# First depth of Q and K projected straight into its rows; maxima 9 units ahead; four activation buffers

### Which function is being tuned?

```python
qkv = einsum('bse,ef->bsf', x, w_qkv)                  # x: (4, 1024, 128)
scores = einsum('bhsd,bhtd->bhst', q, k) / sqrt(8)     # 16 heads
out = softmax(scores) @ v;  a = out @ w_out
x = layernorm(x + a)
weights, indices = top_k(softmax(x @ router_w.T), 2)   # 8 experts
h = silu(x @ gate_e) * (x @ up_e);  y_e = h @ w2_e     # 256 inner channels
x = layernorm(x + sum of the 2 chosen weight_e * y_e)
```

### What was edited?

The weights' columns are reordered so that the first 32 of Q and of K are those of depth 0, four slots of 8 dimensions. They are spread on VectorE to 128 columns (`w_rows_sb`), so that one product puts every term of depth 0 in its row; ScalarE (times -1 on the rows that want the high part, rounded) and VectorE (an add) leave the high or low part there. Only depths 1 to 3 are laid by DMA, from late projections (`LATE`) interleaved with the first maxima. The first two pairs of heads both lie at depth 0. `AHEAD` goes from 10 to 9, the first turn of maxima from 2 units behind to 1, the idle products before the loop go away and those within it start at n = -3. The rounding of the experts' weights moves into the attention loop. In the feed-forward stage there are four buffers of activations for two, the shares are multiplied two steps behind, and the second group's norm, router and shares move one to three steps later.

```diff
...
-ROW_GROUPS = [(0, 1), (1, 2), (2, 4)]
-AHEAD = 10
-TURN_AFTER = 2
-IDLE_FIRST, IDLE_STEP, IDLE_MORE = 32, 6, 3
+SIGNS = 4
+ROW_GROUPS = [(1, 2), (2, 4)]
+AHEAD = 9
+TURN_AFTER = 1
+IDLE_STEP, IDLE_MORE = 6, 3
+IDLE_FROM = -3
...
+SILUS = 4
+SLAG = 2
...
-    return 2 * (quad % 2), 2 * (quad // 2) + odd
+    return (0, 2, 2, 0)[pair % 4], pair // 2
...
+    depths = [(0, 1), *ROW_GROUPS]
+    return [head_at[at, slot] * D + d for first, last in depths for slot in range(SLOTS) for d in range(D) for at in range(first, last)]
...
+LATE = [("q", 0), ("k", 0), ("k", 1), ("v", 0), ("v", 1)]
+LATE_PARTS = 3
...
+        FIRST = [(QX[:, 0, :], psO[:, :], 0, 0), (KX[:, 0, 0:BANK], psM[:, :], 1, 0), (KX[:, 0, BANK:S], wide[1][:, 0:BANK], 1, 1)]
...
-            sp.dma_start(wqkv_sb[:, E:2 * E], w_qkv[:, E:2 * E]).then_inc(wqkv_in[1], 16)
             sp.dma_start(xT_sb[:, 0:BANK], xT[:, 0:BANK]).then_inc(x_in[0], 16)
-            sp.dma_start(wqkv_sb[:, 0:E], w_qkv[:, 0:E]).then_inc(wqkv_in[0], 16)
+            sp.wait_ge(qk_in, 16)
+            sp.wait_ge(x_in[0], 16)
             sp.dma_start(xT_sb[:, BANK:S], xT[:, BANK:S]).then_inc(x_in[1], 16)
-            sp.dma_start(wqkv_sb[:, 2 * E:3 * E], w_qkv[:, 2 * E:3 * E]).then_inc(wqkv_in[2], 16)
-            sp.dma_start(head_rows_sb[:, :], head_rows).then_inc(head_rows_in, 16)
+            sp.dma_start(w_v_sb[:, :], w_qkv[:, 2 * E:3 * E]).then_inc(v_in, 16)
...
             for i in range(len(ROW_GROUPS)):
+                for t in Q_TERMS:
+                    lay_q(sp, i, t)
                 for t in K_TERMS:
                     lay_k(sp, i, t)
-                if i > 0:
-                    for t in Q_TERMS:
-                        lay_q(sp, i, t)
...
-                if pg < NX - WBUF:
-                    e = WBUF + pg
+                if 3 <= pg < 3 + NX - WBUF:
+                    e = WBUF + pg - 3
...
+            def low_part(i):
+                pool.wait_ge(part_high, i + 1)
+                pool.wait_ge(late_read, i + 1)
+                nc.gpsimd.tensor_tensor(parts_of(i, 1), late_x[:, i, :], parts_of(i, 0).bitcast(F32), ALU.subtract).then_inc(part_low, 1)
...
+            def project_late(j):
+                kind, half = LATE[j]
+                if late_bank(j) is psM:
+                    take_misc(late_read, j + 1)
+                else:
+                    pe.wait_ge(*((late_read, j - 1) if j > 1 else (first_laid, 1)))
+                if kind == "v":
+                    pe.wait_ge(v_in, 16)
+                    pe.wait_ge(x_in[half], 16)
+                    tiles = KEY_TILES // 2
+                    for u in range(tiles):
+                        token = (half * tiles + u) * P
+                        last = nc.tensor.matmul(late_bank(j)[:, u * P:(u + 1) * P], xT_sb[:, token:token + P], w_v_sb[:, :], start=True, stop=True)
+                else:
+                    last = nc.tensor.matmul(late_bank(j)[:, :], w_qk_sb[:, 0 if kind == "q" else 1, :],
+                                            xT_sb[:, half * BANK:(half + 1) * BANK], start=True, stop=True)
+                last.then_inc(late_projected, 1)
...
-            pe.wait_ge(zero_ready, 1)
-            pe.wait_ge(part_low, 3)
-            idle_products(IDLE_FIRST, psO[:, 0:G])
             for n in range(-AHEAD, ENTRIES + LAG):
                 if 0 <= n < ENTRIES:
                     score(n)
                 if n + AHEAD < ENTRIES:
                     score_max(n + AHEAD)
-                if n < LAG:
+                if n + AHEAD < len(LATE):
+                    project_late(n + AHEAD)
+                if n == IDLE_FROM:
+                    pe.wait_ge(zero_ready, 1)
+                    pe.wait_ge(late_read, len(LATE))
+                if IDLE_FROM <= n < LAG:
                     idle_products(IDLE_STEP, psO[:, 0:G])
...
-                if f == 4:
+                if f == 5:
                     turn_x1(1)
                 if f < STEPS:
                     up(f)
-                if f == 4:
+                if f == 6:
                     route(1)
                 if f == 1:
                     project_out(1)
                 if f >= DLAG:
                     down(f - DLAG)
-                if f == 6:
+                if f == NX:
...
+            act.dma_start(w_qk_sb[:, :, :].rearrange("p k c -> p (k c)"), w_qkv[:, 0:2 * E]).then_inc(qk_in, 16)
+            act.dma_start(signs_sb[:, :], head_rows).then_inc(signs_in, 16)
+            act.wait_ge(zero_ready, 1)
+            nc.scalar.activation(unread[:, :], zero_sb[:, 0:1], ACT.Identity)
...
+            def lift_first(i):
+                if i == 0:
+                    act.wait_ge(signs_in, 16)
                 act.wait_ge(projected, i + 1)
-                nc.scalar.copy(parts[:, 0, :], source).then_inc(part_high, 1)
-            def keep_v(half):
-                tiles = KEY_TILES // 2
-                act.wait_ge(v_projected, (half + 1) * tiles)
-                act.wait_ge(vx_ready, 1)
-                nc.scalar.copy(VX[:, half * tiles:(half + 1) * tiles, :, 0:D],
-                               wide[1][:, half * BANK:(half + 1) * BANK].rearrange("p (u h d) -> p u h d", u=tiles, d=D)).then_inc(v_kept, 1)
+                scale, bias = signs("q" if i == 0 else "k")
+                nc.scalar.activation(lift[:, i, :], FIRST[i][1], ACT.Identity, scale=scale, bias=bias).then_inc(lifted, 1)
...
+            def read_late(j):
+                kind, half = LATE[j]
+                act.wait_ge(late_projected, j + 1)
+                if kind == "v":
+                    tiles = KEY_TILES // 2
+                    act.wait_ge(vx_ready, 1)
+                    nc.scalar.copy(VX[:, half * tiles:(half + 1) * tiles, :, 0:D],
+                                   late_bank(j)[:, :].rearrange("p (u h d) -> p u h d", u=tiles, d=D)).then_inc(late_read, 1)
+                else:
+                    nc.scalar.copy(parts_of(j, 0), late_bank(j)[:, :]).then_inc(part_high, 1)
+                    nc.scalar.copy(late_x[:, j, :], late_bank(j)[:, :]).then_inc(late_read, 1)
...
-            for e in range(4):
-                high_weights(e)
...
-                if n % 4 == 2 and n > 0 and 4 + n // 4 < NX:
-                    high_weights(4 + n // 4)
+                if n + AHEAD < len(LATE):
+                    read_late(n + AHEAD)
+                if n % 4 == 2 and n > 0 and n // 4 < NX:
+                    high_weights(n // 4)
...
-                need(act, h_done, f - 1)
-                nc.scalar.activation(silu_sb[:, f % 2].rearrange("p b t -> p (b t)"), psB[f % 2][:, 0:BANK], ACT.Silu).then_inc(silu_done, 1)
+                need(act, h_done, f - SILUS + 1)
+                nc.scalar.activation(silu_sb[:, f % SILUS].rearrange("p b t -> p (b t)"), psB[f % 2][:, 0:BANK], ACT.Silu).then_inc(silu_done, 1)
...
+            nc.vector.memset(w_rows_sb[:, :, :], 0.0).then_inc(weights_cleared, 1)
+            def lay_first(i):
+                rows, source, _, _ = FIRST[i]
+                dve.wait_ge(lifted, i + 1)
+                nc.vector.tensor_tensor(rows, source, lift[:, i, :].bitcast(F32), ALU.add).then_inc(first_laid, 1)
+            nc.vector.memset(QX[:, 1:DEPTH, :].rearrange("p a t -> p (a t)").bitcast(F32), 0.0).then_inc(q_cleared, 1)
+            dve.wait_ge(weights_cleared, 1)
+            dve.wait_ge(qk_in, 16)
+            for which in range(2):
+                rows = w_rows_sb[:, which, :].rearrange("p (s r) -> p s r", r=STRIDE)
+                done = nc.vector.tensor_copy(rows[:, :, 0:TERMS], w_qk_sb[:, which, 0:SLOTS * D].unsqueeze(2).to_broadcast([P, SLOTS * D, TERMS]))
+            done.then_inc(rows_spread, 1)
+            for i in range(2):
+                lay_first(i)
...
+                    if m == 0:
+                        lay_first(2)
...
             for f in range(STEPS):
                 up_times(f)
                 if f == 1:
-                    inverse_root(1)
-                    norm1(1)
-                if f == 3:
-                    rank_logits(1)
-                    mark_taken(1)
-                if f == 4:
-                    share(1)
-                if f == NX + 1:
-                    share_times(NX)
-                if f != NX:
-                    share_times(f)
-                if f == 0:
                     residual(1)
                     for t in range(GT):
                         residual_statistics(1, t)
                     moments(1)
                     add_eps(1)
+                if f == 3:
+                    inverse_root(1)
+                    norm1(1)
+                if f == 6:
+                    rank_logits(1)
+                    mark_taken(1)
+                if f == 7:
+                    share(1)
+                if f >= SLAG:
+                    share_times(f - SLAG)
                 if f == NX + 5:
                     statistics2(0)
+            for f in range(STEPS - SLAG, STEPS):
+                share_times(f)
...
```

(94 more changed lines are left out.)

15 lines of the change are left out of this document (4 added, 11 removed).

### Where does the old version spend its time?

How to read it: one execution, slowest core, us unless ns; L and a number is a source line. 1 busy time by engine, 2 the same in 40 slices (tenths; PEclk the granted TensorE clock), 3 DMA queues, 4 the chain that set the end, 5 groups by cost and what they waited for, 6 DMA issues and landing times.

```text
span 168.9 us, 4463 instructions; the slowest of 8 cores (164.6 to 168.9 us)
## 1 busy us (share of the span) xinstructions
PE 153.0 (91%) x1874; PEld 106.9 (63%) x1874; DVE 120.5 (71%) x215; ACT 96.1 (57%) x142; POOL 24.3 (14%) x36
## 2 busy tenths in 40 slices
PE   0896699999999999999999999999995999999950
PEld 0275355666666565565665666666794999999930
DVE  4130569988899999999999899905148994766733
ACT  3155000378889887788788867999741852232100
POOL 8949300020332000000000000110001100000001
PEclk9999879999999999999999999999999999999997
DMA  4798970232130000000000000000230005100000
GB/s 95 208 295 210 202 173 1 94 98 56 41 94 6 0 4 2 4 0 4 4 0 4 0 4 0 4 6 0 99 155 0 2 6 189 60 0 4 0 31 31
DMA packets 6675, 9.25 MB, mean 55 GB/s; under 512 B 1104, under 2 KB 4016, under 8 KB 6656
## 3 DMA queue, kind: packets, MB, share of 16 engines
q1 hardware_dynamic: 6560, 8.77, 18.4%
q0 software_dynamic: 96, 0.20, 0.5%
HBM read 6.30 MB, written 0.28 MB: 39 GB/s over the span
## 4 chain that ended last, share of the span: by engine, by line
PE 71%; DMA 10%; issue 7%; DVE 5%; ACT 3%; POOL 2%; SPq 1%; POOLq 0%; DVEq 0%; ACTq 0%
PE psO L475 19%; PE wide L457 13%; PE wide L438 11%; PE psO L411 7%; PE wide L607 5%; DMA QX<-q_parts 3%; DMA share_in<-share_scratch 3%; PE wide L573 3%; PE wide L575 3%; PE wide L574 3%; DMA xT_sb<-xT 3%; ACT probs L660 2%; PE psM L491 2%; PE psM L497 2%; PE wide L398 1%
## 5 line engine op out<-in xcount | busy, mean ns | idle before, releaser
L766 DVE TENSOR_REDUCE maxima<-wide 128x2 f32<-128x1024 f32 x64 | 77.5, 1221 | 14.2 <-PE wide L438 13.0
L660 ACT ACTIVATE probs<-wide 128x1024 f32<-128x1024 f32 x64 | 65.6, 1026 | 17.1 <-PE wide L457 15.8
L475 PE MATMUL psO<-probs,VX 128*32 128x128 f32 x1024 | 41.0, 279 | 0.3
L438 PE MATMUL wide<-KX,QX 32*128 32x512 f32 x128 | 31.7, 491 | 3.2 <-DMA QX<-q_parts 2.9
L475 PEld LDWEIGHTS psO<-probs,VX 128*32 128x32 f32 x1024 | 24.2, 109 | 13.2 <-issue 10.5
L457 PE MATMUL wide<-QX,KX 32*128 32x256 f32 x256 | 32.1, 328 | 0.0
L457 PEld LDWEIGHTS wide<-QX,KX 32*128 32x128 f32 x256 | 18.9, 183 | 11.0 <-issue 9.1
L573 PE MATMUL wide<-x1T_hi,w_hi 128*128 128x256 f32 x64 | 20.4, 319 | 1.9 <-DVE silu_sb L912 1.9
L728 ACT ACTIVATE silu_sb<-wide 128x512 f32<-128x512 f32 x16 | 9.6, 599 | 19.9 <-PE wide L575 12.2
L575 PE MATMUL wide<-x1T_hi,w_lo 128*128 128x256 f32 x64 | 18.0, 281 | 0.0
L574 PE MATMUL wide<-x1T_lo,w_hi 128*128 128x256 f32 x64 | 18.0, 281 | 0.0
(11 more groups left out here) (92 smaller groups left out, 107.1 us busy)
## 6 DMA issues: line engine op xcount, KB each, us to landing
w_in<-w SPq DMA_DIRECT2D x8, 256.0 KB, 3.7
share_in<-share_scratch SPq DMA_DIRECT2D x2, 768.0 KB, 5.3
w_sb<-w SPq DMA_DIRECT2D x8, 128.0 KB, 4.9
KX<-k_parts SPq DMA_DIRECT2D x6, 128.0 KB, 3.9
KX<-k_parts SPq DMA_DIRECT2D x3, 256.0 KB, 3.8
xT_sb<-xT SPq DMA_DIRECT2D x2, 256.0 KB, 3.6
share_in<-share_scratch SPq DMA_DIRECT2D x2, 256.0 KB, 3.6
QX<-q_parts SPq DMA_DIRECT2D x3, 128.0 KB, 3.7
```

The lines of the kernel that those rows point to most:

```text
L438: last = nc.tensor.matmul(target[:, head * BANK:(head + 1) * BANK], QX[rows, at, token:token + P], KX[rows, at, half * BANK:(half + 1) * B ...
L475: last = nc.tensor.matmul(psO[at:at + VCOLS, pg % 2 * P:(pg % 2 + 1) * P], VX[:, j * KT + k, 2 * pair + head, :], probs[:, n % PBUF, head ...
L660: nc.scalar.activation(probs[:, n % PBUF].rearrange("p h t -> p (h t)"), wide[buffer_of("scores", n)][:, :], ACT.Exp, scale=SCALE).then_in ...
L766: nc.vector.tensor_reduce(maxima[:, pg % 2, half, :, tile], wide[buffer_of("maxima", m)][:, :].rearrange("p (h k) -> p h k", h=2), AX_X, A ...
```

### How long did it take before?

| | |
|---|---|
| median of 3 runs | 169.34 us (169.05 to 171.69) |
| profiled execution: its time, its span on the slowest core | 170.93 us, 168.9 us |
| spans of the 8 cores | 164.6 to 168.9 us |
| mean granted TensorE clock | 0.983 on core 7, 0.990 to 0.997 on the others |
| busy: TensorE, VectorE, ScalarE, GpSimd | 91%, 71%, 57%, 14% |
| TensorE busy from 31 to 60 us, and from 60 to 100 us | 28.90 of 29.00 us, 39.78 of 40.00 us |
| loads of the first half of x and of the K weights | landed by 4.08 us |
| six idle products, from 18.66 us and from 19.86 us | 0.83 us, 1.46 us |
| from 110 us on: ScalarE's SiLU waited for VectorE's product with the shares | 7.7 us, 4 times |

### What was expected?

The prediction took waits at the start and in the feed-forward stage to matter, with TensorE 99% busy between, passing on the start's gain. 169.34 - 5.3 (start) - 1.8 (feed-forward) + 0.9 (lower clock) = 163.1 us, range 159.4 to 166.4.

### Faster or slower?

Run time went up by 6.0%.

The change made the kernel slower: 179.54 us (median of 4 runs, 179.08 to 180.20) against 169.50 us, ratio 1.0605 with a 95% interval of 1.0556 to 1.0654.

A forecast was written before the change was run, and what follows sets the result against it.

The forecast's parts named there:

- 1.8 us in the feed-forward stage: Feed-forward stage, where TensorE is busy 4.13 of 6.00 us: four activation buffers should return about 1.8 of the 1.87 us.
- I put 0.9 us: Before the first scores: TensorE idles some 5 us and may return at the lower clock for a while, costing 0.9 us.
- The gain of the start is passed on: From first scores to feed-forward stage: TensorE is 99% busy, so the 5.3 us gained at the start carries through.
- 99% busy: TensorE's load from the first scores to the feed-forward stage, taken to mean that the start's gain is passed on.
- First scores at 26.5 us, 5.3 us earlier: Start: the shift leaves at 23 to 24.5 us, takes at most 3.2 us, and scores start near 26.5, not 31.80.
- the shift's place in the queue: Start: the first shift's transfer stands on SyncE behind all laid rows and three loads, delaying scores beyond the maxima's 21.5 us.
- The first maxima were put at 10.5 us: Start: loads near 4 us, three projections of at most 2.05 us each, a lift and an add; 8 us sooner.
- The low part of K: Start: K's low parts come after the late projections, which share TensorE and ScalarE with the maxima, near 16.5 us.
- the 31.80 us to compare with: Start of the first attention scores in the kernel before, from which the forecast counted its 5.3 us gain.
- 2 us of slack: Feed-forward stage: later shares of the second group have some 2 us of slack for the four-buffer change.
- The way to the other side: Shift leaves as late as before (28.6 us); half clock after idling costs 2 us, eating the feed-forward gain: about 169 us.

### Why was the prediction wrong?

The forecast was 163.1 us (159.4 to 166.4), from 5.3 us gained at the start, 1.8 us in the feed-forward stage and 0.9 us lost to the clock. The kernel took 179.54 us, 10 us more than before.

**The main cause is the half clock of TensorE, which the change brings on by gaps in its work.** On the slowest core the mean clock fell from 0.983 in the profiled run before to 0.911 or 0.912 in each run after. In the profiled run this core ran at half clock until 43 us, after 5.3 us without work ahead of the first scores, and again from 122 to 132 us. Its attention stage took 97.3 us, where a core that kept its clock took 90.8 with the same schedule; from its last scores to its end it took 49.9 us, where two cores at full clock took 47.9 and 48.1. Together some 8.4 us are the clock's. With the gap ahead of the first scores filled with products of zeros, one core kept 0.994 throughout and had a span of 169.9 us, for 177.3; 1.2 us of the 169.9 are a wait for late shares that the slowest core of the changed kernel did not have.

With the gaps closed the same change took 164.35 us with every core at 0.988 or more. Three edits closed them: the first shift (the turned maxima that the first scores wait for) was sent ahead, GpSimd's work was moved off VectorE's joins (each takes the larger of two maxima for every query), and the router was moved off the step of the attention loop in which VectorE also normalizes an output.

The rest is no matter of the clock. On a core at full clock the changed kernel would still have been some 3 us slower than an undisturbed core of the kernel before: it began its scores 1.3 us later (30.1 us, where the middle one of seven cores before had 28.8), took 3.9 us longer in the attention stage and 2.4 us less from there on. With the 8.4 us that makes, to 0.1 us, the 11.3 us between 177.3 and the 166.0 us of the middle one of those seven.

Point by point:

- *"I put 0.9 us" on the lower clock.* This is the step that failed most. The kernel before showed the lower clock on the profiled core alone, after 2.89 us of idling, and the cores that idled up to 1.5 us there had lost nothing. The forecast took it for a short local cost. After 5.3 to 6.4 us idle all eight cores fell to 0.50 and stayed there for 4 to 13 us of an attention stage in which TensorE had no slack. Four of them fell again at the end of the stage, behind a gap that the forecast did not see. And the time is that of the worst of eight cores: what one core suffers in a run counts in full.
- *The gain of the start is passed on.* It was not. The attention stage took 92.1 to 97.3 us on the changed kernel's cores, for 86.9 before. Even at full clock it was 90.8 us: 2.8 us of that went away with the joins and the router moved, the other 1.1 us did not. The forecast read "99% busy" as a bound of TensorE alone and never priced what moved into the stage. With all eight roundings of the experts' weights in the attention stage in place of four, the kernel before with the new feed-forward part took 169.22 us for 167.09. And GpSimd's products stretched four of the joins from 0.16 to 1.1 us on VectorE, which had been busy for 37.28 of 40.00 us before and now was for 38.40.
- *First scores at 26.5 us, 5.3 us earlier.* They came at 30.1 us. That the shift's place in the queue, and not the maxima, would hold them was right, and sending it first moved them to 24.8 us. Three terms were off. The first maxima were put at 10.5 us and came at 13.08: the forecast had no term for the two copies that spread the weights, and they took 3.48 us and ended 0.1 us after GpSimd's memset. The low part of K was ready at 20.1 us, not 16.5. Two of the loads ahead of the shift took 1.21 us each to issue. And the 31.80 us to compare with was itself the start of a core that had idled and lost clock: on the other seven the kernel before began its scores at 27.5 to 29.1 us, so that even 26.5 would have been a gain of about 2 on them.
- *1.8 us in the feed-forward stage.* Right in mechanism and close in size: TensorE lost its 1.9 us of idling there, and with this part alone the cores took 2.2 us less from their last scores to their end. The kernel took 167.09 us for 170.55, 1.3 to 2.8% less. The "2 us of slack" of the later shares did not quite do: in that kernel TensorE waited 0.4 to 1.0 us for them on five of the eight cores.
- *The way to the other side* (a shift that leaves as late as before, and a half clock after the idle stretch) named the right mechanism and mis-sized it: 2 us of clock and "about 169 us", for 8.4 us and 179.5.

The copies held up beside GpSimd's memset agree with the Trainium skill, SBUF — State Buffer, "Who interferes with whom": a copy in a two-port mode and a GpSimd instruction shut each other out for a whole instruction. Here the copies ended at 7.6 us on every core, whether they began at 4.2, 4.5 or 4.7 us; that they ran in such a mode is inferred from this.

What stays open: of the three edits that closed the gaps the last one was never run alone. That the router's gap of 0.56 us is what took the clock at the end of the attention stage (from seven of the eight cores with the start filled and the joins kept short) rests on its place just ahead of the fall, and on the fall's absence where the router was moved, in a kernel that also starts its scores 5 us earlier. A stretched join was never put into an otherwise clean kernel either. The kernel with the gaps closed ran on another chip than those with the shift ahead or the gap filled; the kernel before took 170.58 and 170.55 us on the two. Why one core falls after a gap and its neighbour does not, no trace shows.

### What carries over to other kernels?

Where TensorE is near 100% busy, price a change first by the gaps that it opens in it, even gaps of under a microsecond, and only then by the work it removes: 30 us at half clock cost one core 9 us of its attention stage (99.8 us for 90.8), more than the 4 us by which the best of these kernels began its scores sooner. Before you take a time from the slowest core's trace, see whether that core had its clock. When small work moves to "idle" engines, look at what runs on the neighbour at that very entry, and look at the order of the queue that carries the first thing the next stage waits for.

### What did the runs show of the hardware?

- Gaps that sum to 0.6 to 0.9 us can be followed by half clock. TensorE had been busy 3.14 and 3.24 of 4 us (two kernels), or 1.44 of 2 us, and the granted clock was 0.50 within the next 4 us. Not every core falls: in the same kernels others went through the same gap at 1.00, and in the changed kernel itself no core fell at the stretched joins. The Trainium skill, TensorE: Matmul & The Clock Gate, section "A second HAM failure mode: psum-queue depth-cycling", tells of short idling between groups of matmuls under which the clock swings between its two levels; these traces agree in that gaps of under 1 us stand ahead of the falls.
- Once down, a core stayed at 0.50 for 20 us (58 to 78) and 30 us (64 to 94) although TensorE was busy for all of it, 28.00 of 28.00 us in one stretch. After the idle stretch ahead of the scores it was 4 to 13 us of work.
- The slowest core's clock was worth about 1.1 us for each 0.01: in the kernel with the filling products 0.994 went with a span of 169.9 us and 0.892 with 181.4 us.
- A VectorE join of 128x4 with two inputs in SBUF took 0.16 us, and 1.10 to 1.16 us where a GpSimd product of 1.27 us had begun up to 0.2 us ahead of it. Where the same product began 0.2 us after the join, the join took 0.16 us.
